# Routing of the first half of the tokens inside the attention stage, the shared expert after the routed blocks, and the turned rows copied by ScalarE

### Which function is being tuned?

```python
mod = (silu(c) @ wmod)                     # sa, ca, ga, sb, cb, gb; ga and gb kept at 0.25 or more in size
h = layernorm(x) * (1 + ca) + sa
x = x + ga * attention(h)                  # 16 heads of 64, causal softmax, w_o
h = layernorm(x) * (1 + cb) + sb
logits = h @ router_w.T + router_bias      # 32 experts
w, idx = top_k(softmax(logits), 4); w = w / sum(w)
routed = sum_j w_j * down[idx_j] @ (silu(gate[idx_j] @ h) * (up[idx_j] @ h))    # hidden 128
shared = sdown @ (silu(sgate @ h) * (sup @ h))                                  # hidden 512
x = x + gb * (routed + shared)
```

### What was edited?

- The 16 tiles of the first part (batches 0 and 1, done when half of attention is) get their layernorm statistics, h, logits, top 4 and slots inside attention, spread over passes 17 to 31, on all engines; `Part.route` is the routing of one part, cut into 59 groups of VectorE instructions. Their 64 scatters are issued by GpSimd from unit 9 of pass 29 on, 2 or 3 to a unit.
- After attention, statistics and routing are computed for the second part alone. The expert weights are turned as before.
- `experts` starts with the routed blocks. The shared expert follows them; its sums and the weighted gathered rows are added up in one loop of VectorE.
- In the routed blocks ScalarE and not VectorE copies the turned rows from PSUM to SBUF. The numbers of four experts, not two, are packed in one word.

```diff
+STATS_PASS, ROOT_PASS, LOGIT_PASSES, ROUTE_PASS = 17, 18, (20, 26), 27
+SCATTER_AT = (ROUTE_PASS + 2) * STEPS + 9
...
-        layernorm_stats(nc, sem, "ln2", xs, mean, rstd)
-        h = sb("h2", [P, ALL, D])
+        attention(nc, sem, xs, mod, ident, mean, rstd, x_tok, c, wmod, w_q, w_k, w_v, w_o, sorted_h, zeros_in, h[0],
+                  weight, slot, quad_experts, router_w, router_bias, scattered[0])
+        layernorm_stats(nc, sem, "ln2", xs, mean[1], rstd[1], (slice(PT, PT + TILES), slice(PT + TILES, ALL)))
+        h.append(sb("h2_second", [P, PT, D]))
...
+class Part:
+    GROUPS, COUNTED, PLACED, SLOTS_DONE, NUMBERED, PAIRED = 59, 27, 36, 46, 49, 51
...
+    def route(self, nc, dve, n, bank, placed, weight, slot, quad_experts):
+        v, each = nc.vector, [P, PT, E]
+        ts, by_slot = self.tiles, [P, PT, TOPK]
+        dve.wait_ge(self.steps, n) if n > 0 else dve.wait_ge(self.logits_done, PT // TILES)
+        if n == 0:
+            for t in range(PT):
+                last = v.max(self.top[:, t, :], self.logits[:, t, :])
+        elif n == 1:
+            for t in range(PT):
+                last = v.max_index(self.top_at[:, t, :], self.top[:, t, :], self.logits[:, t, :])
...
+        elif n == 10:
+            last = v.memset(self.earlier[:, 0, :], 0.0)
+        elif n < self.COUNTED:
+            t = n - 11
+            last = v.tensor_tensor(self.earlier[:, t + 1, :], self.earlier[:, t, :], self.chosen[:, 0, t, :], ALU.add)
+        elif n == self.COUNTED:
+            dve.wait_ge(self.counts_full, 1)
+            last = v.tensor_tensor(self.over, bank[:, 0:E].unsqueeze(2).to_broadcast([P, E, PT]),
+                                   self.full_blocks[:].unsqueeze(1).to_broadcast([P, E, PT]), ALU.is_gt)
...
+        elif n == self.PLACED:
+            dve.wait_ge(self.place_full, 1)
+            last = v.tensor_tensor(self.place[:], placed, self.row0[:].unsqueeze(1).to_broadcast(each), ALU.add)
+        elif n < 45:
+            j = (n - 37) // 2
+            if n % 2 == 1:
+                last = v.tensor_tensor(self.picked[:, 0], self.place[:], self.hot[:, j], ALU.mult)
+            else:
+                last = v.tensor_reduce(self.slot_f[:, :, j], self.picked[:, 0], AX.X, ALU.add)
+        elif n == 45:
+            last = v.tensor_copy(slot[:, ts], self.slot_f[:])
...
+                sent = [0]
+                def scatter(count):
+                    for n in range(sent[0], min(sent[0] + count, PT * TOPK)):
+                        if n == 0:
+                            pool.wait_ge(zeros_in, 16 * PARTS * ZERO_DMAS)
+                            pool.wait_ge(h2_ready, 2)
+                            pool.wait_ge(part.steps, Part.SLOTS_DONE)
+                        t, j = n // TOPK, n % TOPK
+                        nc.gpsimd.indirect_dma_start(sorted_h[0], bass.IndirectOffsetOnAxis(ap=slot[:, t, j:j + 1], axis=0),
+                                                     h2[:, t, :], None).then_inc(scattered, 16)
+                        sent[0] = n + 1
...
+                        if it * STEPS + u >= SCATTER_AT:
+                            scatter(2 if kb >= CT * ch else 3)
...
+                            if it - 1 == ROOT_PASS:
+                                wait(wot_copied, 3)
+                            if it - 1 in LOGIT_PASSES:
+                                wait(part.logits_done, LOGIT_PASSES.index(it - 1) + 1)
+                            if it - 2 == ROUTE_PASS:
+                                wait(placed_done, 1)
...
+                        if i == 10 and it in (ROOT_PASS, *LOGIT_PASSES, ROUTE_PASS + 1, ROUTE_PASS + 3):
+                            wait(shift_done, it * CH + 3)
+                        if i == 10 and it == ROOT_PASS:
+                            wait(part.rw_in, 16)
+                            tr(ps_p[:, 0:E], part.rw[:], ident[0:E, 0:E]).then_inc(wot_full, 1)
+                        if i in (10, 11) and it in LOGIT_PASSES:
+                            turn_h2(LOGIT_PASSES.index(it), i - 10)
+                        if i == 10 and it == ROUTE_PASS + 1:
+                            part.count(nc, pe, ps_p)
+                        if i == 11 and it == ROUTE_PASS + 1:
+                            part.rank(nc, pe, ps_p[:])
+                        if i == 10 and it == ROUTE_PASS + 3:
+                            part.number_blocks(nc, pe, ps_p, ident)
...
+                        if it == STATS_PASS and i >= CT:
+                            squares2(i // TILES, range(i % CT * 2, i % CT * 2 + 2))
+                        if it == ROOT_PASS and i == 1:
+                            act.wait_ge(var_done, 3)
+                            nc.scalar.activation(var[:, 0:PT], var[:, 0:PT], ACT.Sqrt).then_inc(root_done, 1)
+                        if it == ROUTE_PASS and i == 8:
+                            part.exponentials(nc, act, weight)
...
+                        if it in LOGIT_PASSES and i >= 10:
+                            turned_out(LOGIT_PASSES.index(it), i - 10)
+                        if it == ROUTE_PASS + 1 and i == 11:
+                            wait(part.place_full, 1)
+                            nc.scalar.copy(part.place[:].rearrange("p t e -> p (t e)"), ps_p[:]).then_inc(placed_done, 1)
...
+                def routing_at(it, i):
+                    if it == ROUTE_PASS:
+                        return {0: range(0, 1), 2: range(1, 2), 4: range(2, 4), 5: range(4, 6), 6: range(6, 8),
+                                7: range(8, 11), 8: range(11, 15), 9: range(15, 19), 10: range(19, 23),
+                                11: range(23, Part.COUNTED)}.get(i, range(0))
+                    if it == ROUTE_PASS + 1:
+                        return range(Part.COUNTED, Part.COUNTED + 1) if i == 10 else range(0)
+                    if it == ROUTE_PASS + 2:
+                        return {0: range(28, 30), 1: range(30, 33), 2: range(33, 36), 3: range(36, 38), 4: range(38, 40),
+                                5: range(40, 42), 6: range(42, 44), 7: range(44, 46), 9: range(46, 48), 10: range(48, 49)
+                                }.get(i, range(0))
+                    if it == ROUTE_PASS + 3 and i == 11:
+                        return range(49, 52)
+                    if it == ROUTE_PASS + 4 and 2 < i < 10:
+                        return range(49 + i, 50 + i)
+                    return range(0)
...
+                        if it in LOGIT_PASSES and 3 <= i < 7:
+                            h2_step(LOGIT_PASSES.index(it), i - 3)
+                        route(routing_at(it, i))
...
+    ORDER = (2, 3, 0, 1)
...
+                normalise(0, 2)
+                dve.wait_ge(part.bias_in, 16)
+                normalise(1, 3)
+                for n in range(2):
+                    low_rows(n, ORDER[n])
+                    logits_out(n)
+                for n in range(Part.GROUPS):
+                    if n == 3:
+                        low_rows(2, 0)
+                    if n == 10:
+                        low_rows(3, 1)
+                    part.route(nc, dve, n, ps_m, ps_m[:].rearrange("p (t e) -> p t e", e=E), weight, slot, quad_experts)
...
-                pool.wait_ge(zeros_in, 16 * PARTS * ZERO_DMAS)
-                for g in range(PARTS):
-                    for t in range(g * PT, (g + 1) * PT):
-                        for j in range(TOPK):
-                            nc.gpsimd.indirect_dma_start(sorted_h[g], bass.IndirectOffsetOnAxis(ap=slot[:, t, j:j + 1], axis=0),
-                                                         h[:, t, :], None).then_inc(scattered[g], 16)
+                for t in range(PT):
+                    for j in range(TOPK):
+                        nc.gpsimd.indirect_dma_start(sorted_h[1], bass.IndirectOffsetOnAxis(ap=slot[:, PT + t, j:j + 1], axis=0),
+                                                     h[1][:, t, :], None).then_inc(scattered[1], 16)
...
+                def shared():
+                    for full in (xt_done, gated, hidt_done, yb_done):
+                        pe.wait_ge(full, PAIRS_OF_BLOCKS + 2)
+                    prepare(0, 0)
+                    pe.wait_ge(wt_ready, 1)
+                    hidden(0, 0, 0)
+                    for n in range(TOPK):
+                        for ch in range(CHUNKS):
+                            if ch + 1 < CHUNKS:
+                                hidden(n, n % 2, ch + 1)
+                            elif n + 1 < TOPK:
+                                pe.wait_ge(wt_ready, n + 2)
+                                hidden(n + 1, (n + 1) % 2, 0)
+                            if ch == CHUNKS // 2 and n + 1 < TOPK:
+                                prepare(n + 1, (n + 1) % 2)
+                            shared_down(n, n % 2, ch)
...
-                pe.wait_ge(y_added, TOPK * CHUNKS + 2)
+                        for p in range(2):
+                            pe.reg_mov(kept[p], ids[BODY // 2 - 1 + p])
                 body(0, True, False)
```

(154 more changed lines are left out.)

612 lines of the change are left out of this document (314 added, 298 removed).

### What did one profiled run look like?

How to read it: one execution, slowest core, us unless ns; L and a number is a source line. 1 busy time by engine, 2 the same in 40 slices (tenths; PEclk the granted TensorE clock), 3 DMA queues, 4 the chain that set the end, 5 groups by cost and what they waited for, 6 DMA issues and landing times. The chain is left out here.

```text
span 1701.7 us, 27530 instructions
## 1 busy us (share of the span) xinstructions
PE 1461.5 (86%) x9262; PEld 843.8 (50%) x9263; DVE 1212.7 (71%) x2256; ACT 656.7 (39%) x1089; POOL 362.9 (21%) x537
## 2 busy tenths in 40 slices
PE   5999999999999999999999999999360989999600
PEld 3455544545455454545545455554150878667500
DVE  6867777776877877787786877767658557666852
ACT  4744444444444444444444444444260222111100
POOL 1100011010000100000010001000000777537475
PEclk9999999999999999999999999999685999999855
DMA  9100000000000000000000000000040225556422
GB/s 363 42 2 2 2 1 2 2 2 2 2 2 2 2 2 2 2 2 2 2 2 1 2 2 2 2 1 2 11 139 3 69 73 176 164 143 176 123 76 58
DMA packets 111642, 70.74 MB, mean 42 GB/s; under 512 B 32513, under 2 KB 103713, under 8 KB 111521
## 3 DMA queue, kind: packets, MB, share of 16 engines
q1 hardware_dynamic: 103184, 51.95, 10.4%
q0 software_dynamic: 8192, 16.79, 3.5%
q10 hardware_dynamic: 144, 0.39, 0.1%
HBM read 32.67 MB, written 35.65 MB: 40 GB/s over the span
## 5 line engine op out<-in xcount | busy, mean ns | idle before, releaser
L836 DVE TENSOR_REDUCE part_max<-ps_mx 128x2 f32<-128x256 f32 (+1 forms) x379 | 363.1, 958 | 207.5 <-PE ps_mx L402 134.5
L688 ACT ACTIVATE probs_t<-ps_st 128x1024 f32<-128x1024 f32 (+3 forms) x384 | 311.5, 811 | 400.5 <-PE ps_st L382 341.7
L305 POOL TENSOR_SCALAR_AFFINE_SELECT probs_t<-probs_t 128x256 f32<-128x256 f32 x256 | 111.2, 434 | 1081.9 <-ACT probs_t L688 1081.9
L427 PE MATMUL ps_o<-probs_t,v_two 128*64 128x512 f32 (+3 forms) x1536 | 330.8, 509 | 0.1
L906 DVE TENSOR_TENSOR sums<-sums,probs_t 128x1024 f32<-128x1024 f32 (+3 forms) x256 | 218.1, 852 | 17.1 <-POOL probs_t L305 16.6
L382 PE MATMUL ps_st<-q_hi,k_hi 64*128 64x512 f32 (+2 forms) x768 | 174.1, 450 | 1.4 <-DVE part_max L836 1.4
L382 PEld LDWEIGHTS ps_st<-q_hi,k_hi 64*128 64x128 f32 x768 | 71.6, 183 | 193.0 <-issue 152.3
L427 PEld LDWEIGHTS ps_o<-probs_t,v_two 128*64 128x64 f32 x1536 | 78.9, 135 | 142.8 <-issue 105.2
L1439 POOL DMA_INDIRECT sorted_h<-h,slot x128 | 122.8, 959 | 125.6 <-POOLq L1111 86.9
L1449 POOL DMA_INDIRECT fetched<-sorted_y,slot x128 | 123.0, 961 | 88.9 <-issue 38.4
L398 PE MATMUL ps_mx<-k_hi,q_hi 64*128 64x256 f32 (+1 forms) x758 | 134.3, 350 | 6.4 <-DVE part_max L836 4.3
(11 more groups left out here) (272 smaller groups left out, 2349.5 us busy)
## 6 DMA issues: line engine op xcount, KB each, us to landing
sorted_h<-zeros SPq DMA_DIRECT2D x24, 512.0 KB, 6.9
rows<-sorted_h SPq DMA_DIRECT2D x48, 256.0 KB
sorted_y<-y_rows SPq DMA_DIRECT2D x48, 256.0 KB
xs<-in_L_attn_x_BSE SPq DMA_DIRECT2D x4, 512.0 KB, 9.5
inv_row<-inv_parts SPq DMA_DIRECT2D x128, 4.0 KB
raw<-in_L_ffn_gate_w SPq DMA_DIRECT2D x8, 256.0 KB, 3.3
raw<-in_L_ffn_up_w SPq DMA_DIRECT2D x8, 256.0 KB, 3.8
raw<-in_L_ffn_down_w SPq DMA_DIRECT2D x8, 256.0 KB, 4.3
```

The lines of the kernel that those rows point to most:

```text
L305: nc.gpsimd.affine_select(out=d, in_=d, compare_op=ALU.is_ge, fill=0.0, base=0, pattern=[[0, 2], [1, P]], channel_multiplier=-1).then_inc( ...
L427: last = mm(ps_o[cols, off:BANK], v_two[:, p // 2 % 2, kb, p % 2, cols], probs_t[:, u % RING, hd, off:BANK], start=(kb == 0), stop=(kb == ...
L688: nc.scalar.activation(probs_t[:, u % RING, :, off:BANK], ps_st[:, u % 2, :, off:BANK], ACT.Exp).then_inc(exp_done, 1)
L836: nc.vector.tensor_reduce(part_max[:, :, m], banks[:, :, 0:n], AX.X, ALU.max, negate=True).then_inc(max_done, 1)
```

### What were the times without the change?

| | |
|---|---|
| time, median of 3 runs | 1704.11 us (1701.81 to 1708.49) |
| profiled execution: time, span | 1703.47 us, 1701.7 us |
| PE busy | 1461.5 us (86%) |
| DVE busy | 1212.7 us (71%) |
| ACT busy | 656.7 us (39%) |
| POOL busy | 362.9 us (21%) |
| mean granted TensorE clock | 0.938 |

### What happened to the run time?

The edit saved 4.7% of the run time.

The changed kernel takes 1623.53 us (median of 4 runs, 1622.72 to 1627.22) against 1704.73 us of the kernel before on the same chip (1701.81 to 1708.49): ratio 0.9527, 95% interval 0.9503 to 0.9551. It is 81 us faster; the forecast was 1611 us with a range of 1590 to 1642.

What follows compares the result with a forecast made beforehand. The prediction took TensorE to bound attention and, after it, a chain of waits through GpSimd's scatters and gather. Its sum was 1704 - 82 - 35 - 6 + 5 + 25 = 1611 us, range 1590 to 1642.

Steps and rivals of the forecast that it cites:

- shorter statistics and routing: Behind attention: half of the statistics' 12 us and an estimated third of the 88 us to the first scatter go, together 35 us.
- No scatter ahead of the first block: Between routing and the routed blocks: about 82 us of GpSimd's scatter removed, as the scatters are issued inside attention.
- The shared expert hides the last gather: At the kernel's end: the shared expert, behind the blocks, makes about 105 us against the present tail of 100, 5 more.
- The copy handed to ScalarE: In the routed blocks: worth little, 6 us, as TensorE is busy nine tenths in most slices.
- 25 us for attention: In attention: TensorE's added transposes and logits (about 10 us), VectorE's overfull passes 27 and 29 and GpSimd's scatters, 25 us in all.
- run at its limit: In attention: GpSimd's scatters, 1.28 us each, 2 or 3 to a 3.1 us unit, run at its limit ahead of the masks.
- The way to slower: In attention's last passes: masks and maxima queue, TensorE starves, its clock falls to 0.50 to 0.57; 1740 us, slower 0.04.

### Why was the prediction right, and where its terms were off?

The measured 1623.53 us lies in the range of 1590 to 1642, 12.5 us above the forecast. The main cause is that TensorE's 80 us of shared expert moved from a stretch where it stood beside the first scatter to one where TensorE was idle, and that the first scatter, done inside attention, no longer holds that first stretch either. In the kernel before the scatter of the first part stood beside the shared expert, and the last gather stood beside nothing: TensorE was idle for the last 100 us. The change does the scatter inside attention and puts the shared expert beside the last gather. Both halves are needed: with the scatters put back behind routing, and the rest of the change kept, the kernel took 1682.2 us; with the shared expert put back ahead of the blocks, 1696.9 us. The shorter statistics and routing (31 us) and the faster blocks (16 us) roughly pay for the 43 us by which attention grew.

- **No scatter ahead of the first block (82 us), shorter statistics and routing (35 us): right.** From the end of attention to the first product of the blocks it is 74.9 us instead of 187.8, 113 us less against 117. With the scatters put back there it took 156.8 us, so they were worth 81.9 and the shorter statistics and routing 31.0. The prediction took the scatter for the wait to be removed and booked the shared expert as moved. Both have to be said: with the shared expert put back there instead it took 153.0 us, as TensorE needs 80 us for it (76.7 busy), and it alone holds the blocks back almost as long.
- **The shared expert hides the last gather, 5 us given back: right.** The forecast took VectorE's work as what fills the new tail, 105 us. Measured from the last start of a gate-and-up product to the end: 107.5 against 102.4 us in the kernel before. VectorE is busy 86 of the last 101 us and waits for no gather there; the last 37 us are a chain of its instructions.
- **The copy handed to ScalarE, 6 us: right in size.** With the copy back on VectorE the kernel took 1630.0 us, 6.4 more.
- **Missed: the packing of four experts in a word.** The prediction gave it no term. With two experts in a word again, and so one register load for each pair of blocks, between that pair's products, the kernel took 1638.0 us: 14.5 us more, 13.6 of them in the blocks. In the kernel before TensorE's weight loads for these products waited 40.7 us on "issue", time in which the profile shows nothing that they wait for; in the changed one it is 1.3. That row was in the trace of the kernel before, in a stage that seemed full at nine tenths busy. The blocks shortened by 15.9 us instead of 6.
- **Too small: 25 us for attention, measured 43.** Statistics and routing cost about 21 us in passes 16 to 29, most of the 25. The failed step is the one on GpSimd, that 2 or 3 scatters (1.28 us each) to a unit of 3.1 us "run at its limit": the last two passes lost 23 us. It failed twice. First, the 3.1 us are those of a middle pass. The scatters fall in the last two passes, which have less to project and prepare: they took 32.6 and 21.9 us for 12 units each in the kernel before, 2.7 and 1.8 us a unit. GpSimd needs 0.6 + 2 x 1.26 = 3.1 us for a unit with a mask (16 of the 24) and 3 x 1.26 = 3.8 us for one without (8 of them), together 80 us. Second, a scatter right behind a mask is longer than the others, 1.33 us in the mean (19 of them) against 1.01, so from the first mask of these 24 units to the last scatter in them it was 84 us. The two passes took 77.4 instead of 54.5 us: GpSimd set their pace. With one scatter in a unit they took 55.7 us and the kernel 1605.5.
- **Together:** 43.4 - 112.9 - 15.9 + 5.1 = -80.3 us, forecast 25 - 117 - 6 + 5 = -93. Attention was forecast 18 us too cheap and the way to the first block 4 us too cheap, the blocks 10 us too dear.
- **The way to slower** (TensorE starved and its clock falling in the last passes) began but stayed short: in the last 72 us of attention TensorE was busy 50 us at a mean granted clock of 0.71, against 63 us at 0.93 in the kernel before. Over the last 53 us of attention with one scatter in a unit it was 0.88. The loss lasts for part of the last two passes, not for the 150 us that the warning took; in the 40 us before, the clock was still 1.00.

Not settled: of the 21 us of statistics and routing inside attention, how much is TensorE's own added work and how much waits on VectorE; no run takes one away alone. The traces give a hint: from pass 16 to pass 29 TensorE is busy 15 us more than in the kernel before (513 against 499) and idle 6 to 7 us more.

### What carries over to other kernels?

Work put on an engine off the critical path must be held against the length of the steps it lands in, not against the mean step: the steps at the end of this pipeline are shorter (1.8 us against 3.1), and GpSimd, busy 21% of the span in the kernel before, set their pace. When a wait is taken away, look for what stands beside it (here 80 us of TensorE's own work) and find the idle stretch to which that can go. A row "issue" ahead of a matmul in a full stage is worth a look: one register load in each of 96 pairs of blocks, between the pair's two products, cost 14 us in all.

### What did the runs show of the hardware?

- A scatter is an instruction of about 0.96 us on GpSimd and the next starts 0.30 us later, 1.26 us apart; directly behind a mask it took 1.33 us in the mean (19 of them) and up to 2.0. Its data land later: in the kernel before the last scatter of the first part started at 1397.09 us and ended at 1398.05, and its data had landed at 1399.32, 2.23 us after its start, by the chain of waits. The Trainium skill says in "Perfetto Trace Analysis", section "DMA Instruction — SWDGE (GPSIMD)", that the profile's end of such an instruction is the end of writing descriptors, not of moving the data. This trace agrees, by the 1.3 us from that end to the landing.
- Against the kernel without scatters in attention, one scatter in a unit lengthened the last two passes by 0.6 us in all; 2 or 3 in a unit lengthened them by 22 us.
- With a register load on TensorE's queue in the middle of each pair's products, TensorE's rows show a gap of 0.1 to 0.5 us there in 29 of 96 pairs, 8.8 us in all, and the stage takes 13.6 us longer; with one load for two pairs, behind the products, there is none.
